# Fewer completion reports from TensorE in a graph-attention and expert kernel

## Chip, cores and metric

The kernel runs on one core of a Trainium2 chip. The metric is the device time of one execution in microseconds (us), as the median of several runs. Durations of single instructions and waits come from one profiled execution.

## What is computed

There are 3125 nodes with 256 features, and 53125 directed edges (25000 pairs in both directions and one loop per node), sorted by destination. The features are normalised, passed through two graph-attention layers, added back, normalised again, and passed through a mixture of 8 experts of which each node takes 2. Cut to what matters:

```python
def _gat(x, src, dst, W, a_src, a_dst, b, heads, ch, concat):
    h = (x @ W).reshape(n, heads, ch)
    es = (h * a_src).sum(-1)
    ed = (h * a_dst).sum(-1)
    e = leaky_relu(es[src] + ed[dst], 0.2)
    w = exp(e - segment_max(e, dst)[dst])
    alpha = w / segment_sum(w, dst)[dst]
    out = segment_sum(h[src] * alpha[:, :, None], dst)
    return (out.reshape(n, heads * ch) if concat else out.mean(axis=1)) + b

h = relu(layernorm(_gat(x, src, dst, W1, a1_src, a1_dst, b1, 4, 64, True)) * ln_g + ln_b)
x = x + _gat(h, src, dst, W2, a2_src, a2_dst, b2, 1, 256, False)
probs = softmax(xt @ Wr + br); top_p, top_idx = top_k(probs, 2)
h = gelu(einsum('end,edh->enh', xe, W1) + b1)      # 8 experts, 256 -> 1024
y = einsum('enh,ehd->end', h, W2) + b2             # 1024 -> 256
x = x + sum of the 2 chosen experts' y, weighted
```

## The kernel before, in words

The nodes form 25 tiles of 128 rows (`NT` = 25). Each attention layer handles some destination tiles as **dense** ones and the others as **edge** tiles. In a dense tile the attention weights of all 3125 sources against the tile's destinations are made as a matrix, multiplied by a count of edges, and TensorE (PE) multiplies it into the sources' features. In an edge tile only the edges that exist are handled: their source rows are gathered from HBM by GpSimd (POOL), weighted, and PE sums them by destination.

Every engine runs its own instruction stream, written out by hand, and waits on semaphores. An instruction with `.then_inc(s, n)` adds n to semaphore s when it is complete; this is called a **report** here. A waiting engine stands in `wait_ge(s, value)`, and all that is queued behind it on that engine stands with it.

- **Layer 1** (about 78 to 620 us): the dense tiles come in five blocks of 1, 3, 3, 3 and 3 tiles (`B1`), each block in 25 **dense steps**, 125 in all (`Q1`). A step has one matmul for each of the 4 heads (L1340), with a report to `s_mm` each. ScalarE (ACT) makes the step's scores ahead of it (L1058), and VectorE (DVE) multiplies them by the counts (L1946).
- **Window visits** stand between the heads' matmuls. They make the counts of the next blocks. A **window** is 16 destinations; it takes 3 visits of PE (L1194), each a product of two one-hot tables, `ohs` (a ring of 4 windows) and `ohk` (a ring of 8 visits), which DVE makes in `onehots` (L1684, L1688). There are 112 windows, so 336 visits, each with a report to `s_vis`. The 24 visits of the first tile come before layer 1. ACT copies a finished window out (`window_out`, L906).
- **Edge pairs** of layer 1: a pair covers 32 destinations and takes 5 visits of PE (`pair_visit1`, L1296; 4 small matmuls each), placed behind the 4 heads of a dense step, the fifth behind the fourth. Each visit reports to `s_pv`. 46 pairs are handled, in most of the program one in every second step. ACT copies out a finished pair (`pair_out`, L1022). Windows and pairs take turns in two PSUM banks, and `wait_bank` lets PE into a bank when the use before the last has been copied out.
- **Gathers**: POOL's `gather_rows` (L826) issues 5 indirect DMAs for a pair into one of 3 row slots (4 in layer 2). Each of the five waits for the visit of the pair that held the slot before. DVE's `pair_weights1` (L1848, L1867, L1871) makes the weights from the gathered rows.
- **Layer 2** (620 to 950 us): 175 dense steps (L1419), and 42 pairs in 21 **couples**; a couple takes 5 rounds, of 2 pairs each (`edge_pairs2`, L1389), and each round reports to `s_pv`. ACT makes scores (L1137) and the edges' exponents (L1126), DVE the weights (L1890 to L1892 and L2006).
- From 950 us on the nodes are sorted to their experts, and the experts' matmuls run until 1419 us (L1468, L1476). The change does not touch them.

ACT's stream in layer 1 is fixed: in step q it copies out what step q - 2 of PE finished, windows and pairs in PE's order, and then makes the scores of a later step. The scores go into a ring of 3 steps (`SLOTS1`), in layer 2 of 8 (`SLOTS2`).

Of the kernel before, what the change touches and what calls it, by code (L numbers as in the profile page):

```python
# [5 lines left out]
P = 128  # L6
N, D = 3125, 256
HEADS, CH = 4, 64
# [15 lines left out]
WIN = 16  # L24
# [90 lines left out]
def last_pair2(t):  # L115
    return last_pair(t) - SKIP
# [127 lines left out]
def build(nc, x, src, dst, g_w1, g_a1s, g_a1d, g_b1, g_lng, g_lnb, g_w2, g_a2s, g_a2d, g_b2,  # L244
# [19 lines left out]
    with ExitStack() as ctx:  # L264
# [348 lines left out]
            before = len(range(k, PAIRS, ROW_SLOTS[0])) if k < ROW_SLOTS[0] else 0  # L613
            return GL2[k], s_g[k], 16 * PAIR * (before + (n - PAIRS) // ROW_SLOTS[1] + 1)

        def visited(n, m):

            if n < PAIRS:
                return n * PAIR + m + 1
            return (PAIRS + (n - PAIRS) // 2 * 2) * PAIR + 2 * (m + 1)  # L620

        def pair_of(n):

# [165 lines left out]
        def _(pool):  # L789
# [30 lines left out]
            def gather_rows(n, table, width):  # L820
                to, s_in, _ = slot_of(n)
                m = pair_of(n)
                before = n - ROW_SLOTS[n >= PAIRS] if (n if n < PAIRS else n - PAIRS) >= ROW_SLOTS[n >= PAIRS] else -1
                for k in range(PAIR):
                    after(pool, s_pv, visited(before, k) if before >= 0 else 0)
                    pool.indirect_dma_start(to[:, k, 0:width], None, table,  # L826
                                            bass.IndirectOffsetOnAxis(idx_e[:, m * PAIR + k:m * PAIR + k + 1], 0)).then_inc(s_in, 16)

# [7 lines left out]
            pool.wait_ge(s_lk, 2)  # L836
            for n in range(PAIRS):
                gather_rows(n, rows1, T1W)
            pool.wait_ge(s_mm, Q1 * HEADS)
            pool.wait_ge(s_pv, PAIRS * PAIR)  # L840
            for par in range(2):
                pool.wait_ge(s_cst[par], 16 * sum(CB[b][1] for b in range(par, len(CB), 2)))
            pool.wait_ge(s_ht, 16 * NT)
# [45 lines left out]
        def _(act):  # L889
# [8 lines left out]
            def window_out(w):  # L898
                t = w // PER_TILE
                b = block_of(t)  # L900
                act.wait_ge(s_vis, (w + 1) * VISITS)
                if b >= 2 and w == CB[b][0] * PER_TILE:
                    act.wait_ge(s_a, (b - 1) * NT)
                    act.wait_ge(s_cst[b % 2], 16 * sum(CB[a][1] for a in range(b % 2, b - 1, 2)))
                i, wi = t - CB[b][0], w % PER_TILE
                act.activation(C1[b][:, :, i * P + wi * WIN:i * P + (wi + 1) * WIN],  # L906
                               bank_of(("window", w))[:, 0:KEYS].rearrange("p (h d) -> p h d", d=WIN), ACT.Copy).then_inc(s_cw, 1)
# [100 lines left out]
            def sums_out(b):  # L1008
                n = B1[b][1] * P
                after(act, s_tr, B1[b][0])  # L1010
                for h in range(HEADS):
                    act.wait_ge(s_mm, ((b + 1) * NT - 1) * HEADS + h + 1)
                    act.activation(OT[0:CH + 1, h, 0:n], bank[h][0:CH + 1, 0:n], ACT.Copy).then_inc(s_ot, 1)

            def pair_out(p):
                t, k = NE + p // (P // PW), p % (P // PW)
                i = (t - NE) % 2
                act.wait_ge(s_pv, (p + 1) * PAIR)
                if k == 0:
                    after(act, s_oe, t - NE - 1)  # L1020
                for h in range(HEADS):
                    ins = act.activation(XE[2 * WIN * k:2 * WIN * (k + 1), i, 0, h * (CH + 1):(h + 1) * (CH + 1)],  # L1022
                                         bank_of(("pair", p))[2 * WIN * h:2 * WIN * (h + 1), h * (CH + 1):(h + 1) * (CH + 1)], ACT.Copy)
                ins.then_inc(s_qd, 1)
# [27 lines left out]
            for b, (t0, k) in enumerate(B1):  # L1052
                if b:
                    act.wait_ge(s_vl, 16 * b)
                for s in range(NT):
                    after(act, s_mm, (q - SLOTS1 + 1) * HEADS)
                    for h in range(HEADS):
                        ins = act.activation(S1[q % SLOTS1][:, h * k * P:(h + 1) * k * P].rearrange("p (t n) -> p t n", n=P),  # L1058
                                             (vb1 if b else vb0)[:, 0:k, h, :], ACT.Copy, scale=u1[:, s, h:h + 1])
                    ins.then_inc(s_r, 1)  # L1060
                    if s == 1 and b > 0:
                        sums_out(b - 1)
                    for w, v, u in VISITS_AT.get(q - 2, ()):
                        if v == VISITS - 1:
                            window_out(w)
                    for p in PAIR1_AT.get(q - 2, ()):
                        pair_out(p)
                    if q == 8:
                        keys_out(1)
                    hooks1(q)  # L1070
                    q += 1
# [20 lines left out]
            def hooks2(q):  # L1092
                for g, i, t in tiles_at(G2, copy_of, q):
                    e = E2[t]
                    after(act, s_on, NE + e - 1)
                    if g.dense:
                        j = t // 2
                        act.wait_ge(s_mm, Q1 * HEADS + (j + 1) * NT)
                        sums = bank[(j % 2) * 2 + t % 2]
                    else:  # L1100
                        act.wait_ge(s_pv, visited(PAIRS + last_pair2(t), PAIR - 1))
                        sums = bank[4 + t % 2]
                    act.activation(XB[:, e % 2, 0, 0:W2T], sums[:, 0:W2T], ACT.Copy).then_inc(s_xb, 1)
                for g, i, t in tiles_at(G2, turn_of, q):
                    e = E2[t]
                    act.wait_ge(s_T, 2 * NT + e + 1)
                    after(act, s_H, 2 * NT + e - 3)
                    act.activation(xnT[:, e % 4, :, :], bank[6][:, 0:D].rearrange("p (k n) -> p k n", k=2), ACT.Copy).then_inc(s_TS, 1)
# [21 lines left out]
            for m in range(END2 + AHEAD_ACT):  # L1130
                if m < Q2:
                    j, s = divmod(m, NT)
                    k = B2[j][1]
                    if s == 0:
                        act.wait_ge(s_vbs, VB2[j] + 1)
                    after(act, s_mm, (Q1 * HEADS + m - SLOTS2 + 1) if m >= SLOTS2 else 0)
                    act.activation(S2[m % SLOTS2][:, 0:k * P], vb2[j % 2][:, 0:k * P], ACT.Relu,  # L1137
                                   scale=pu2[:, s, 0:1], bias=np2[:, s, 0:1]).then_inc(s_r, 1)
                for p in PAIR2_AT.get(m, ()):
                    exponents(p)  # L1140
                q2 = m - AHEAD_ACT
                if q2 in ROWS_AT:
                    rows_out(ROWS_OF[q2])
                hooks2(q2)
# [25 lines left out]
        def _(pe):  # L1170
# [18 lines left out]
            def visit(w, v, u):  # L1189
                if v == 0:  # L1190
                    wait_bank(("window", w))
                pe.wait_ge(s_oh, u + 1)
                lo, hi = REACH[v]
                pe.matmul(bank_of(("window", w))[:, 0:KEYS].rearrange("p (h d) -> p h d", d=WIN)[:, :, lo:hi], ohs[:, w % 4, v, :],  # L1194
                          ohk[:, u % 8, 0:NT * (hi - lo)].rearrange("p (h d) -> p h d", h=NT), start=(v == 0), stop=(v == VISITS - 1)).then_inc(s_vis, 1)

            def keys_T(g):
                pe.wait_ge(s_un, g + 1)
# [90 lines left out]
            def pair_visit1(p, m):  # L1289
# [4 lines left out]
                for h in range(HEADS):  # L1294
                    r, c = slice(h * PW, (h + 1) * PW), slice(h * (CH + 1), (h + 1) * (CH + 1))
                    ins = pe.matmul(sums[r, c], W1C[p % 2][m][:, r], slot_of(p)[0][:, m, c], start=(m == 0), stop=(m == PAIR - 1))  # L1296
                ins.then_inc(s_pv, 1)

            def hooks1(q):
                for g, i, t in tiles_at(G1, spread_of, q):  # L1300
# [26 lines left out]
            for b, (t0, kt) in enumerate(B1):  # L1327
                w_ = kt * P
                for s in range(NT):
# [3 lines left out]
                    for h in range(HEADS):  # L1333
# [3 lines left out]
                            pe.wait_ge(s_a, q + 1)  # L1337
                        if s == 0 and b:
                            pe.wait_ge(s_ot, (b - 1) * HEADS + h + 1)
                        pe.matmul(bank[h][0:CH + 1, 0:w_], slots[:, s, h * (CH + 1):(h + 1) * (CH + 1)], S1[q % SLOTS1][:, h * w_:(h + 1) * w_],  # L1340
                                  start=(s == 0), stop=(s == NT - 1)).then_inc(s_mm, 1)
                        for p in PAIR1_AT.get(q, ()):
                            pair_visit1(p, h)
                    if q == 6:
# [36 lines left out]
            def edge_pairs2(p):  # L1381
# [4 lines left out]
                for m in range(PAIR):  # L1386
                    for o in (p, p + 1):
                        k = o % (P // PW)
                        ins = pe.matmul(bank[4 + t % 2][k * PW:(k + 1) * PW, 0:W2T], W2[k][:, m, :], slot_of(PAIRS + o)[0][:, m, 0:W2T],  # L1389
                                        start=(m == 0), stop=(m == PAIR - 1))  # L1390
                    ins.then_inc(s_pv, 2)

            def hooks2(q):
                for g, i, t in tiles_at(G2, turn_of, q):
# [85 lines left out]
        def _(v):  # L1480
# [199 lines left out]

            def onehots(w, k, u):
                if k == 0:
                    after(v, s_vis, (w - 3) * VISITS)
                    v.tensor_tensor(ohs[:, w % 4, :, :], iota_b[:, :].unsqueeze(1).broadcast_to([P, VISITS, P]),  # L1684
                                    lo_s[:, w, :].unsqueeze(2).broadcast_to([P, VISITS, P]), ALU.is_equal)
                after(v, s_vis, u - 7)
                lo, hi = REACH[k]
                v.tensor_scalar(ohk[:, u % 8, 0:NT * (hi - lo)], iota_r[k][:, :], kk_s[:, k, w:w + 1], None, ALU.is_equal).then_inc(s_oh, 1)  # L1688

# [51 lines left out]
            def general_build(layer):  # L1741
# [14 lines left out]
                for of, at in ((s_i[:, :], slice(0, ROWS)), (glx[:, 0:LOOP_ROWS], slice(ROWS, ROWS + LOOP_ROWS))):  # L1756
# [3 lines left out]
                    at_once(v.tensor_scalar(pk[:, 0:k], of, 3, 0x1F0, ALU.logical_shift_right, ALU.bitwise_and), n + 3)  # L1760
                    at_once(v.tensor_copy(ghi_f[:, at], pk[:, 0:k]), n + 4)
                    n += 4
                v.wait_ge(s_vis, VISITS * DW if layer else N_FIRST)

                def onehots_of(jj):
                    for k in range(4):
# [89 lines left out]
            def pair_weights1(p):  # L1856
# [5 lines left out]
                v.wait_ge(s_in, there)  # L1862
                c = p // 2
                v.wait_ge(s_ve[c % 2], 16 * (c // 2 + 1))
                after(v, s_pv, (p - 1) * PAIR)
                w = W1[p % 2]
                link(v.tensor_tensor(w.rearrange("p (e h) d -> p e h d", h=HEADS),  # L1867
                                     g[:, :, W1T:T1W].unsqueeze(3).broadcast_to([P, PAIR, HEADS, SPANW]),
# [4 lines left out]
            def pair_weights2(p):  # L1873
                n = PAIRS + p
                t, k = ND + p // (P // PW), p % (P // PW)
                if p == 0:
                    v.wait_ge(s_mm, Q1 * HEADS)
                o = hits(n, False)
                if k == 0 and (t - ND) % 4 == 0:
                    v.wait_ge(s_vbs, ROWS_OF[EDGE_ROWS_AT[(t - ND) // 4]] + 1)  # L1880
                _, s_in, there = slot_of(n)
                v.wait_ge(s_in, there)
                v.wait_ge(s_pe, p + 1)
                after(v, s_pv, visited(n - P // PW, PAIR - 1) if p >= P // PW else 0)
                w = W2[k]

                def of_edge(a):
# [290 lines left out]
```

## Time and profile before

| | |
|---|---|
| median of 3 runs | 1423.06 us (1420.75, 1423.06, 1423.23) |
| profiled execution, its own time | 1421.01 us |
| span of its instructions | 1419.0 us |
| PE busy | 1180.3 us, 83% of the span, 7697 instructions |
| DVE busy | 852.0 us, 60%, 2522 |
| ACT busy | 699.1 us, 49%, 1859 |
| POOL busy | 698.5 us, 49%, 621 |
| gathers of edge rows (L826), on POOL | 402.5 us, 365 (and 94.7 us, 75, into slot `vbb`) |

The span runs from the first to the last instruction; the profiled execution takes 2.0 us more than its span. Busy times overlap. In a row of a timeline "[2.93 <-remote]" says that the engine stood idle for 2.93 us before that instruction, and what the profile holds to have ended it: an instruction of another engine, a DMA, "issue" when it finds no wait, and "remote" when the semaphore event of no instruction lies close to it. In the chain the same thing is called "another core or an unknown queue". "x4" counts instructions that stand one behind the other; a matmul of f32 values is recorded as several passes.

### The profile page before, as it was taken

To read this page: it belongs to the slowest core of one execution; us is meant where nothing else is said; L and a number is where in the kernel's file an instruction comes from. 1 tells how busy PE (TensorE), PEld (TensorE's weight loads), DVE (VectorE), ACT (ScalarE), POOL (GpSimd) and SP (SyncE) were. 2 spreads that over 40 slices of the span, in tenths; PEclk is the share of its full clock that TensorE was granted. 3 is DMA by queue.
4 is the path that set the end of the run, shared out by engine and by line. 5 is a ranking of instruction groups with operands and counts; after the bars stand their busy time and mean duration, and the time that the engine had idled before them with its cause. 6 is when DMAs were issued, how large, how long until landed. Compare 5 with 4: busy or idle time off the path is not lost.

```text
span 1419.0 us, 24470 instructions
## 1 busy us (share of the span) xinstructions
PE 1180.3 (83%) x7697; PEld 821.7 (58%) x7698; DVE 852.0 (60%) x2522; ACT 699.1 (49%) x1859; POOL 698.5 (49%) x621
## 2 busy tenths in 40 slices
PE   3777888988788989856777878682899999999997
PEld 2554333334333434444555556462799999999996
DVE  8699888888799787643675666587322222222222
ACT  3678566756566667632433334251434344334432
POOL 1003777666667662036665666630244555444544
PEclk9889999999999999967898899996899999999999
DMA  5236344634643561163454554533033332323221
GB/s 167 84 107 166 107 110 141 166 88 118 175 110 96 153 174 28 51 228 99 151 185 118 173 172 128 165 109 93 13 97 98 96 94 38 93 39 96 35 37 27
DMA packets 137150, 157.03 MB, mean 111 GB/s; under 512 B 58935, under 2 KB 116504, under 8 KB 137064
## 3 DMA queue, kind: packets, MB, share of 16 engines
q0 software_dynamic: 33616, 73.02, 21.1%
q1 hardware_dynamic: 102888, 82.42, 19.0%
q8 instruction: 44, 0.72, 0.2%
q10 hardware_dynamic: 560, 0.52, 0.1%
q14 instruction: 42, 0.34, 0.1%
HBM read 121.19 MB, written 35.52 MB: 110 GB/s over the span
## 4 chain that ended last, share of the span: by engine, by line
PE 46%; DVE 22%; issue 11%; ACT 10%; another core or an unknown queue 5%; DMA 4%; POOL 2%; DVEq 0%; POOLq 0%; ACTq 0%
PE bank L1468 12%; PE bank L1476 11%; PE bank L1419 8%; ACT ring_a L1058 6%; PE bank L1340 4%; DVE ring_a L1946 3%; PE bank L1389 3%; DVE ohk L1688 3%; POOL arena L826 2%; DVE ohs L1684 2%; DVE st L1541 2%; DMA out_x<-ring_a,si 2%; ACT XE L1022 1%; PE bank L1296 1%
## 5 line engine op out<-in xcount | busy, mean ns | idle before, releaser
L826 POOL DMA_INDIRECT arena<-rows,idx_e x365 | 402.5, 1103 | 325.1 <-issue 92.2
L1340 PE MATMUL bank<-ring_a,slots 128*65 128x384 f32 (+1 forms) x1000 | 352.6, 461 | 28.1 <-DVE ring_a L1946 23.5
L1058 ACT ACTIVATE ring_a<-vbb,slots 128x384 f32<-128x384 f32 x400 | 212.1, 605 | 5.7 <-DMA vbb<-v_rows 4.0
L1419 PE MATMUL bank<-h2t,ring_a 128*128 128x257 f32 x700 | 188.3, 415 | 30.6 <-issue 18.1
L1946 DVE SCALAR_TENSOR_TENSOR ring_a<-ring_a,arena 128x1536 f32<-128x1536 f32 (+1 forms) x125 | 192.0, 1538 | 32.9 <-ACT ring_a L1058 24.2
L1166 ACT ACTIVATE ring_a<-bank,cols 128x128 f32<-128x128 f32 x432 | 128.6, 370 | 160.2 <-PE bank L1468 160.0
L1340 PEld LDWEIGHTS bank<-ring_a,slots 128*65 128x65 f32 x1000 | 126.6, 143 | 106.4 <-issue 57.6
L1419 PEld LDWEIGHTS bank<-h2t,ring_a 128*128 128x128 f32 x700 | 138.6, 207 | 67.3 <-issue 29.5
L872 POOL DMA_INDIRECT gs<-gates,gk x54 | 51.2, 949 | 148.7 <-DVE gk L2098 135.3
L1468 PEld LDWEIGHTS bank<-ring_a,arena 128*128 128x128 f32 x1056 | 123.1, 192 | 1.7
L1468 PE MATMUL bank<-ring_a,arena 128*128 128x128 f32 x1056 | 123.2, 275 | 0.0
L1194 PE MATMUL bank<-ohk,ohs 128*128 128x400 bf16 x336 | 101.1, 307 | 23.3 <-ACT XE L1022 8.7
L1476 PE MATMUL bank<-arena,ring_a 128*128 128x256 f32 x528 | 119.4, 379 | 0.0
L826 POOL DMA_INDIRECT vbb<-rows,idx_e x75 | 94.7, 1263 | 41.8 <-PE bank L1296 26.2
L1137 ACT ACTIVATE ring_a<-vbb,np,pu 128x256 f32<-128x256 f32 x175 | 95.7, 590 | 39.4 <-remote 32.2
L2006 DVE SCALAR_TENSOR_TENSOR ring_a<-ring_a,p,arena 128x256 f32<-128x256 f32 x175 | 79.5, 480 | 57.5 <-ACT ring_a L1137 33.1
L2094 DVE TENSOR_SCALAR ring_a<-bank,cols 128x128 f32<-128x128 f32 x110 | 40.1, 406 | 121.2 <-PE bank L1451 107.6
L861 POOL DMA_INDIRECT ring_a<-xtab,gi x55 | 54.1, 985 | 108.4 <-DVE gi L2086 98.7
L1476 PEld LDWEIGHTS bank<-arena,ring_a 128*128 128x128 f32 x528 | 97.7, 190 | 11.9
L866 POOL DMA_INDIRECT out_x<-ring_a,si x55 | 89.5, 1627 | 21.1 <-issue 16.0
L2102 DVE TENSOR_TENSOR ring_a<-bank,vbb 128x256 f32<-128x256 f32 x54 | 22.9, 424 | 125.8 <-PE bank L1476 119.6
L1022 ACT ACTIVATE XE<-bank 32x65 f32<-32x65 f32 x184 | 39.7, 216 | 112.1 <-remote 49.7
(306 smaller groups left out, 1682.6 us busy)
## 6 DMA issues: line engine op xcount, KB each, us to landing
counts_all<-arena SPq DMA_DIRECT2D x14, 800.0 KB
arena<-counts_all SPq DMA_DIRECT2D x14, 800.0 KB
arena<-in_L_ffn_W SPq DMA_DIRECT2D x8, 1024.0 KB, 7.5
vbb<-v_pairs SPq DMA_DIRECT2D x23, 320.0 KB
arena<-rows,idx_e POOLq DMA_INDIRECT x365
XB<-general_sums SPq DMA_DIRECT2D x38, 130.0 KB
vbb<-in_L_ffn_W SPq DMA_DIRECT2D x4, 1024.0 KB
spare<-in_L_ffn_W SPq DMA_DIRECT2D x4, 1024.0 KB
```

Of the source, the lines that this page charges most:

```text
L826: pool.indirect_dma_start(to[:, k, 0:width], None, table, bass.IndirectOffsetOnAxis(idx_e[:, m * PAIR + k:m * PAIR + k + 1], 0)).then_inc( ...
L866: pool.indirect_dma_start(out, bass.IndirectOffsetOnAxis(si[:, 0:1], 0), ys, None, bounds_check=N - 1, oob_is_err=False, compute_op=ALU.ad ...
L1058: ins = act.activation(S1[q % SLOTS1][:, h * k * P:(h + 1) * k * P].rearrange("p (t n) -> p t n", n=P), (vb1 if b else vb0)[:, 0:k, h, :], ...
L1137: act.activation(S2[m % SLOTS2][:, 0:k * P], vb2[j % 2][:, 0:k * P], ACT.Relu, scale=pu2[:, s, 0:1], bias=np2[:, s, 0:1]).then_inc(s_r, 1)
L1166: act.activation(hid[:, f, :], bank[HB[f // 2]][:, (f % 2) * P:(f % 2 + 1) * P], ACT.Gelu, bias=cols[:, ds(e * FC + f, 1)]).then_inc(s_hg, 1)
L1194: pe.matmul(bank_of(("window", w))[:, 0:KEYS].rearrange("p (h d) -> p h d", d=WIN)[:, :, lo:hi], ohs[:, w % 4, v, :], ohk[:, u % 8, 0:NT * ...
L1340: pe.matmul(bank[h][0:CH + 1, 0:w_], slots[:, s, h * (CH + 1):(h + 1) * (CH + 1)], S1[q % SLOTS1][:, h * w_:(h + 1) * w_], start=(s == 0), ...
L1419: ins = pe.matmul(bank[(j % 2) * 2 + i][:, 0:W2T], S2[q2 % SLOTS2][:, i * P:(i + 1) * P], h2t[:, s, 0:W2T], start=(s == 0), stop=(s == NT ...
L1468: ins = pe.matmul(bank[HB[f // 2]][:, (f % 2) * P:(f % 2 + 1) * P], fw1[c][:, k, f * P:(f + 1) * P], xeT[:, k, :], start=(k == 0), stop=(k ...
L1476: ins = pe.matmul(bank[3][:, 0:D], hid[:, f, :], fw2[c][:, f, :], start=(f == 0), stop=(f == FC - 1))
L1946: v.scalar_tensor_tensor(a, a, 1.0, C1[b][:, s, 0:k * P].unsqueeze(1).broadcast_to([P, HEADS, k * P]), ALU.max, ALU.mult).then_inc(s_a, 1)
L2006: v.scalar_tensor_tensor(a, a, p2[:, s, 0:1], C2[j % 2][:, 0:k, s, :], ALU.add, ALU.mult).then_inc(s_a, 1)
```

## The change

The reports that nobody needs one by one are left out:

- `s_mm` in layer 1: the last head of a step reports, and in the last step of a block every head: 125 + 5 x 3 = 140 reports instead of 500.
- `s_vis`: the last of a window's 3 visits: 112 instead of 336.
- `s_pv`: in layer 1 the last of a pair's 5 visits, 46 instead of 230; in layer 2 the last of a couple's 5 rounds, 21 instead of 105.

That is 852 reports fewer. No instruction is added, removed or moved on any engine. Every wait on these semaphores is recounted (`visited`, `stepped`, `headed`). Where a wait asked for a report that no longer exists, it now waits for the next one that does. This happens in two places: `gather_rows`, where all five gathers now wait for the last visit of the pair (in layer 2: of the couple) that held the slot, and `onehots`, where the first `ohk` of a window waits one visit longer than it did and the third two visits longer.

```diff
-        def visited(n, m):
-            if n < PAIRS:
-                return n * PAIR + m + 1
-            return (PAIRS + (n - PAIRS) // 2 * 2) * PAIR + 2 * (m + 1)
+        def visited(n):
+            return n + 1 if n < PAIRS else PAIRS + (n - PAIRS) // 2 * 2 + 2
+        def stepped(q):
+            last = len([b for b in range(len(B1)) if (b + 1) * NT <= q])
+            return q + last * (HEADS - 1)
+        def headed(b, h):
+            return stepped((b + 1) * NT - 1) + h + 1
...
                 for k in range(PAIR):
-                    after(pool, s_pv, visited(before, k) if before >= 0 else 0)
+                    after(pool, s_pv, visited(before) if before >= 0 else 0)
                     pool.indirect_dma_start(to[:, k, 0:width], None, table,
...
             def window_out(w):
-                act.wait_ge(s_vis, (w + 1) * VISITS)
+                act.wait_ge(s_vis, w + 1)
...
                 for h in range(HEADS):
-                    act.wait_ge(s_mm, ((b + 1) * NT - 1) * HEADS + h + 1)
+                    act.wait_ge(s_mm, headed(b, h))
...
             def pair_out(p):
-                act.wait_ge(s_pv, (p + 1) * PAIR)
+                act.wait_ge(s_pv, p + 1)
...
-                    after(act, s_mm, (q - SLOTS1 + 1) * HEADS)
+                    after(act, s_mm, stepped(q - SLOTS1 + 1) if q >= SLOTS1 else 0)
...
-                        act.wait_ge(s_pv, visited(PAIRS + last_pair2(t), PAIR - 1))
+                        act.wait_ge(s_pv, visited(PAIRS + last_pair2(t)))
...
-                          ohk[:, u % 8, 0:NT * (hi - lo)].rearrange("p (h d) -> p h d", h=NT), start=(v == 0), stop=(v == VISITS - 1)).then_inc(s_vis, 1)
+                          ohk[:, u % 8, 0:NT * (hi - lo)].rearrange("p (h d) -> p h d", h=NT), start=(v == 0), stop=(v == VISITS - 1))
+                if v == VISITS - 1:
+                    ins.then_inc(s_vis, 1)
...
-                ins.then_inc(s_pv, 1)
+                if m == PAIR - 1:
+                    ins.then_inc(s_pv, 1)
...
-                                  start=(s == 0), stop=(s == NT - 1)).then_inc(s_mm, 1)
+                                        start=(s == 0), stop=(s == NT - 1))
+                        if s == NT - 1 or h == HEADS - 1:
+                            ins.then_inc(s_mm, 1)
...
                 for m in range(PAIR):
                     for o in (p, p + 1):
...
-                    ins.then_inc(s_pv, 2)
+                ins.then_inc(s_pv, 2)
...
             def onehots(w, k, u):
                 if k == 0:
-                    after(v, s_vis, (w - 3) * VISITS)
+                    after(v, s_vis, w - 3)
...
-                after(v, s_vis, u - 7)
+                after(v, s_vis, -(-(u - 7) // VISITS))
...
                 v.wait_ge(s_in, there)
-                after(v, s_pv, (p - 1) * PAIR)
+                after(v, s_pv, p - 1)
```

## Rows read from the trace of the kernel before

**Rows 1.** Busy time of each engine, x instructions, in layers 1 and 2.

```profile
core 0: us, PE busy (x) PEld busy (x) DVE busy (x) ACT busy (x) POOL busy (x), PEclk, DMA share, GB/s
130.00:565.00 435.00, 375.46 (x2938) 157.70 (x2939) 364.01 (x772) 286.62 (x706) 284.22 (x228) 0.97 0.47 127
...
620.00:950.00 330.00, 254.46 (x1246) 180.63 (x1246) 205.04 (x753) 121.48 (x308) 209.01 (x210) 0.88 0.49 147
```

**Rows 2.** Chain of waits, 130 to 600 us: shares; then start, us, what.

```profile
by line: ACT ring_a L1058 17.9%; PE bank L1340 12.1%; issue 11.2%; another core or an unknown queue 9.8%; DVE ring_a L1946 7.6%; DVE ohk L1688 4.5%; ACT XE L1022 4.1%; PE bank L1296 3.9%; ACT arena L906 2.9%; DVE ohs L1684 2.9%; PE bank L13
...
161.10 4.75 another core or an unknown queue
...
503.75 4.75 another core or an unknown queue
```

**Rows 3.** Timeline of layer 1, one pair: start, us, engine, line, [idle before <-releaser].

```profile
404.19 0.32 PE L1296 MATMUL bank<-arena,ring_a 128*32 128x65 f32 x8 [1.82 <-ACT arena L906]
...
404.82 1.55 POOL L826 DMA_INDIRECT arena<-rows,idx_e  x1 [2.87 <-PE bank L1296]
...
407.46 0.43 PE L1296 MATMUL bank<-arena,ring_a 128*32 128x65 f32 x16
...
409.48 0.90 ACT L1022 ACTIVATE XE<-bank 32x65 f32<-32x65 f32 x4 [2.93 <-remote]
```

**Rows 4.** Timeline: layer 1's last gather, and a pair after it.

```profile
539.86 1.69 POOL L826 DMA_INDIRECT arena<-rows,idx_e  x1 [0.30 <-issue]
...
552.14 0.43 PE L1296 MATMUL bank<-vbb,ring_a 128*32 128x65 f32 x16
...
552.64 0.90 ACT L1022 ACTIVATE XE<-bank 32x65 f32<-32x65 f32 x4 [1.59 <-PE bank L1296]
```

**Rows 5.** Waits, 130 to 565 us: waiting <- waited for: us in total, times, longest.

```profile
ACT XE L1022 <- remote: 49.7, 15, 4.8
POOL arena L826 <- PE bank L1296: 47.9, 45, 3.6
...
POOL vbb L826 <- PE bank L1296: 26.2, 24, 4.9
```

**Rows 6.** Two stretches of PE: a piece of the chain, a row of the timeline.

```profile
952.44 2.60 PE bank L1419 x12
...
1106.64 3.62 PE L1476 MATMUL bank<-arena,ring_a 128*128 128x256 f32 x16
```

**Rows 7.** Timeline: the last gather of pair 33, and DVE's weights of that pair.

```profile
431.38 1.02 POOL L826 DMA_INDIRECT arena<-rows,idx_e  x1 [0.30 <-issue]
...
438.18 0.48 DVE L1867 TENSOR_TENSOR ring_a<-arena,vbb 128x320 f32<-128x320 f32 x1
```

**Rows 8.** Timeline: DVE behind the first tile; one-hots and their visits in layer 1.

```profile
66.84 0.14 DVE L1705 MEMSET slots<- 128x100 f32 x1 [7.82 <-ACT slots L947]
...
255.17 0.70 DVE L1688 TENSOR_SCALAR ohk<-iota_r,kk_s 128x275 bf16<-128x275 f16 x2
...
256.65 0.26 PE L1194 MATMUL bank<-ohk,ohs 128*128 128x175 bf16 x1
```

**Rows 9.** Timeline of layer 2: a couple's visits on PE, first gathers of couples on POOL.

```profile
679.67 4.06 PE L1389 MATMUL bank<-arena,ring_a 128*32 128x257 f32 x20
...
681.03 0.95 POOL L826 DMA_INDIRECT arena<-rows,idx_e  x1 [5.12 <-PE bank L1389]
...
774.38 1.03 POOL L826 DMA_INDIRECT arena<-rows,idx_e  x1 [2.40 <-PE bank L1389]
...
789.27 0.95 POOL L826 DMA_INDIRECT arena<-rows,idx_e  x1 [2.22 <-remote]
...
926.72 1.13 POOL L826 DMA_INDIRECT arena<-rows,idx_e  x1 [2.55 <-PE bank L1389]
```

**Rows 10.** Waits of PE, 620 to 965 us, columns as in rows 5.

```profile
PE bank L1389 <- issue: 18.6, 23, 1.7
...
PE bank L1419 <- issue: 18.1, 18, 2.5
```

More of the change, by code:

```diff
@@ L838, in _ @@
                 gather_rows(n, rows1, T1W)
-            pool.wait_ge(s_mm, Q1 * HEADS)
-            pool.wait_ge(s_pv, PAIRS * PAIR)
+            pool.wait_ge(s_mm, stepped(Q1))
+            pool.wait_ge(s_pv, PAIRS)
             for par in range(2):
@@ L1097, in hooks2 @@
                         j = t // 2
-                        act.wait_ge(s_mm, Q1 * HEADS + (j + 1) * NT)
+                        act.wait_ge(s_mm, stepped(Q1) + (j + 1) * NT)
                         sums = bank[(j % 2) * 2 + t % 2]
                     else:
-                        act.wait_ge(s_pv, visited(PAIRS + last_pair2(t), PAIR - 1))
+                        act.wait_ge(s_pv, visited(PAIRS + last_pair2(t)))
                         sums = bank[4 + t % 2]
@@ L1135, in _ @@
                         act.wait_ge(s_vbs, VB2[j] + 1)
-                    after(act, s_mm, (Q1 * HEADS + m - SLOTS2 + 1) if m >= SLOTS2 else 0)
+                    after(act, s_mm, (stepped(Q1) + m - SLOTS2 + 1) if m >= SLOTS2 else 0)
                     act.activation(S2[m % SLOTS2][:, 0:k * P], vb2[j % 2][:, 0:k * P], ACT.Relu,
@@ L1193, in visit @@
                 lo, hi = REACH[v]
-                pe.matmul(bank_of(("window", w))[:, 0:KEYS].rearrange("p (h d) -> p h d", d=WIN)[:, :, lo:hi], ohs[:, w % 4, v, :],
-                          ohk[:, u % 8, 0:NT * (hi - lo)].rearrange("p (h d) -> p h d", h=NT), start=(v == 0), stop=(v == VISITS - 1)).then_inc(s_vis, 1)
+                ins = pe.matmul(bank_of(("window", w))[:, 0:KEYS].rearrange("p (h d) -> p h d", d=WIN)[:, :, lo:hi], ohs[:, w % 4, v, :],
+                          ohk[:, u % 8, 0:NT * (hi - lo)].rearrange("p (h d) -> p h d", h=NT), start=(v == 0), stop=(v == VISITS - 1))
+                if v == VISITS - 1:
+                    ins.then_inc(s_vis, 1)
             def keys_T(g):
@@ L1339, in _ @@
                             pe.wait_ge(s_ot, (b - 1) * HEADS + h + 1)
-                        pe.matmul(bank[h][0:CH + 1, 0:w_], slots[:, s, h * (CH + 1):(h + 1) * (CH + 1)], S1[q % SLOTS1][:, h * w_:(h + 1) * w_],
-                                  start=(s == 0), stop=(s == NT - 1)).then_inc(s_mm, 1)
+                        ins = pe.matmul(bank[h][0:CH + 1, 0:w_], slots[:, s, h * (CH + 1):(h + 1) * (CH + 1)], S1[q % SLOTS1][:, h * w_:(h + 1) * w_],
+                                        start=(s == 0), stop=(s == NT - 1))
+                        if s == NT - 1 or h == HEADS - 1:
+                            ins.then_inc(s_mm, 1)
                         for p in PAIR1_AT.get(q, ()):
@@ L1762, in general_build @@
                     n += 4
-                v.wait_ge(s_vis, VISITS * DW if layer else N_FIRST)
+                v.wait_ge(s_vis, DW if layer else N_FIRST // VISITS)
                 def onehots_of(jj):
@@ L1876, in pair_weights2 @@
                 if p == 0:
-                    v.wait_ge(s_mm, Q1 * HEADS)
+                    v.wait_ge(s_mm, stepped(Q1))
                 o = hits(n, False)
@@ L1883, in pair_weights2 @@
                 v.wait_ge(s_pe, p + 1)
-                after(v, s_pv, visited(n - P // PW, PAIR - 1) if p >= P // PW else 0)
+                after(v, s_pv, visited(n - P // PW) if p >= P // PW else 0)
                 w = W2[k]
```

## The prediction, made before the changed kernel was run

> **What bounds the kernel now.** I read the busy times by stage first [rows 1], then the chain of waits [rows 2], then timelines of single pairs [rows 3, 4], and last the tables of waits. In layer 1 (130 to 565 us) PE is busy for 375 of 435 us and DVE for 364, so the two are nearly level, and ACT (287) and POOL (284) have room [rows 1]. The chain there goes from ACT's scores (17.9%) to PE's dense steps and DVE, with 9.8% of 470 us, some 46 us, put down to "another core or an unknown queue" [rows 2]. There is one core, so the reader should ask what these pieces are. They are ACT standing before `pair_out`: the first begins at 161.10 and the last at 503.75, 13 pieces of over 2.6 us, 43.8 us in all [rows 2]. One pair shows how they arise. Its last visit ends at 407.46 + 0.43 = 407.89, but ACT starts to copy at 409.48, 1.59 us later, and had been idle for 2.93 us [rows 3]. After the last gather of the layer (539.86) another pair ends at 552.57 and ACT starts at 552.64, 0.07 us later [rows 4]. The visits, the copy and the wait are the same; what differs is that POOL is issuing gathers in the first case. I conclude that reports of PE land late while POOL issues gathers. The waits of this kind are 15 of the 46 pairs, 49.7 us of idle ACT [rows 5]; measured like the pair above, their reports are 1.57 to 4.79 us late. ACT's stream is fixed, so the scores that PE needs next stand behind such a report.
>
> In layer 2 PE is busy for 254 of 330 us [rows 1], and POOL starts a couple's ten gathers every 14.9 us in the middle of it (774.38, 789.27, nine such starts up to 893.24), after an idle 2.2 to 2.4 us each [rows 9]: there POOL paces PE.
>
> **The change part by part.** The sum is made against the profiled execution, 1421.0 us, which lies 0.14% under the median of 1423.06 and inside the runs' range.
>
> *The reports themselves.* 852 disappear. In layer 2, twelve passes with three reports among them take 2.60 us, 0.217 each; in the experts, sixteen passes with one report take 3.62, 0.226 each, tail included [rows 6]. A report costs PE's stream nothing that these rows show: 0. The Trainium skill ("TensorE: Matmul & The Clock Gate", Part 3, The cost: per-tile semaphore tail) says that increments serialize at about 26.3 ns each; by it the change would save 852 x 26.3 ns = 22.4 us if every one lay on the path, an estimate, and the time would be near 1399. The rows do not agree with that for PE's own pace.
>
> *Layer 1, `pair_out`.* Before, POOL starts the next burst of gathers at 404.82, 0.31 us after the pair's first visit (404.19 + 0.32), and so the burst is in full run (five gathers of 284.22 / 228 = 1.25 us with 0.30 between, 7.7 us [rows 1, 4]) when the fifth visit reports at 407.89 [rows 3]. After, the burst waits for the fifth visit's report, so it cannot delay it. It also has fewer reports ahead of it. The 13 late pairs on the chain had reports late by 31 us altogether (1.6 us in six of them, 2.1 to 4.8 in the rest). The ends are 0 and -31. I take half, **-15**: DVE and PE have only 71 and 60 us of idle time in the whole stage [rows 1], so what ACT no longer waits for will partly turn into waits for DVE; and the 46 pairs come 435 / 46 = 9.5 us apart while a burst fills 7.7 of these, so a late burst can still meet the next pair's last report. What is late next is DVE's multiplication.
>
> *Layer 1, gathers.* POOL starts a burst some 3.4 us later (407.89 + 0.31 against 404.82) [rows 3]. POOL's idle waits for these slots are 47.9 and 26.2 us, so it has room to catch up [rows 5]. Of the pairs with three slots in full use, pair 33 is the tightest: its last gather ends at 431.38 + 1.02 = 432.40 and its weights start at 438.18, 5.8 us later [rows 7]. The delay fits into that: **0**. If the cover goes, a late pair stops DVE, and PE with it; were that so for one pair in ten, five pairs at 3.4 us, the other end would be +17.
>
> *One-hots.* The third table of a window waits two visits longer. At 255.17 DVE makes two tables of which the second, at about 255.4, would now wait for a visit that ends at 256.65 + 0.26 = 256.91, so 1.5 us [rows 8]. Five windows show such a case by the trace, 3.5 us in all; the others have the visit behind them. In the first tile the waits are up to 2.6 us, but DVE then idles for 7.82 us at 66.84 [rows 8], which covers them. Between 0 and +3.5 I take **+1**, as DVE has slack in the dense steps nearest to it. Queued behind each are DVE's multiplication of the step and PE's.
>
> *Layer 2, gathers.* Where POOL stands ready before the couple is done, it now waits for all five rounds. At 679.67 a couple's visits start and last 4.06 us, to 683.73; POOL started at 681.03, after the first round, and would start 2.9 us later [rows 9]. Five couples are like this, from 681.03 to 926.72: 2.9, 0.8, 1.7, 2.0 and 0.7 us, 8 us in all. Most have over 5 us between the gathers' end and the weights. Between 0 and +8 I take **+2**, nearer to the covered end; the last couple has little behind it.
>
> *Layer 2, PE's own stalls.* PE stands before couples and dense steps for 18.6 and 18.1 us in waits that the profile calls "issue" [rows 10]; many come when long runs of reports are outstanding. With 84 fewer of them some should go. Ends 0 and -21: nine paced couples with some 2.3 us of POOL's idle each are what can be gained where POOL sets the pace [rows 9]. I take **-2**, near zero, because a couple's one report is needed at the same point as before, and the dense steps still report one by one.
>
> Everything else (`s_mm` waits, `window_out`, ACT's copies, the weights' waits) waits for the same instruction as before: 0. Sum: 1421.0 - 15 + 1 + 0 + 2 - 2 = **1407.0 us**.
>
> **The rivals.**
>
> *A, nothing comes of it (about 1421, chance 0.17).* Reports are not on the path, or ACT's gain is taken by DVE, which is as busy as PE [rows 1]. For it: reports cost nothing in PE's stream [rows 6]. Against: the 13 pieces stand on the chain itself [rows 2]. The Trainium skill ("VectorE: DVE Perf Modes", The DRAIN you can't avoid) reports that 8 copies with a semaphore after each took the same 13.88 us as with one at the end; no row here shows VectorE in this respect. That the change does not act at all (reports late for a reason apart from their number and from the burst) has a chance of 0.02, with the same time.
>
> *B, slower: layer 2's restart becomes the bound (about 1430, chance 0.16).* POOL paces nine couples [rows 9]. If the report of the whole couple is not there when a burst ends, each next burst is later by four rounds, 4/5 of some 2.3 us, 1.9 us. Nine such are 17 us, with the 8 of the five couples +25, so 1421 - 15 + 1 + 25 - 2 = 1430. It decides from the point where a couple's visits end after POOL's burst. Against: POOL idles for 2.2 us or more at those starts, more than the visits seem to need [rows 9].
>
> *C, more gain (about 1385, chance 0.20).* Fewer reports outstanding also free PE in layer 2: -21 of the 36.7 us [rows 10], so 1421 - 15 - 21 = 1385. For it: PE's stalls have no other cause that the profile names. Against: POOL's pace.
>
> **How the numbers follow.** The forecast has 0.45, A 0.17, no action 0.02, B 0.16 and C 0.20. What a measurement of this kernel can tell from no change is about 0.2%, 2.8 us. Faster by more: nearly all of the forecast, C and a little of A, 0.66. Within: A and no action, less that little, 0.16. Slower: B and the ends of the forecast, 0.18. The forecast's own range is 1398 to 1416. The range that should hold 8 in 10 reaches into C and towards B: 1385 to 1427.
>
> **What would show it.** Right: ACT's waits before `pair_out` called "remote" fall from 49.7 us to below 20 and the chain's "unknown queue" share in layer 1 with them; POOL's bursts start 0.3 us behind the fifth visit; DVE's busy share of layer 1 rises; layer 2 keeps its 14.9 us per couple. Wrong: the reports are as late as before though fewer (A); the couples' period in layer 2 grows to 16 us or more (B) or shrinks to 13 (C); or DVE begins to wait for gathered rows in layer 1.

## The result

The changed kernel took 1402.83 us (median of 10 runs, 1399.18 to 1409.16) beside 1424.25 us for the kernel before (10 runs, 1420.75 to 1436.22): a ratio of 0.984, 95% interval 0.981 to 0.987. Timed again in a later session it took 1407.63 us beside 1418.52 us, 0.994 (0.991 to 0.997). Both are faster; the two sizes are 1.6% and 0.6%, and their intervals do not meet. Of the difference, 5.7 us lie in the kernel before, which was faster in the last session (its medians were 1424 to 1426 in the earlier ones), and 4.8 us in the changed kernel. So versions are compared below by the ratio within one session, and a difference of less than 1% between sessions is not read as an effect.

The profiled execution of the changed kernel took 1405.12 us (span 1403.1), 15.9 us less than that of the kernel before. Where the time went is read from the first and the last start of the dense steps' matmuls. These are the views of two lines of the kernel before, one for each layer; the words "78.3 to 598.1" are the two starts in layer 1:

```profile
L1340 PE MATMUL bank<-ring_a,slots x1000: 270/486/903, 78.3 to 598.1; 128*65 128x384 f32 x133, 128*65 128x128 f32 x34
...
L1419 PE MATMUL bank<-h2t,ring_a x700: 377/380/797, 626.1 to 963.3; 128*128 128x257 f32 x175
```

and the same of the changed kernel, whose line numbers are 7 to 12 higher:

```profile
L1350 PE MATMUL bank<-ring_a,slots x1000: 270/486/903, 77.4 to 590.1; 128*65 128x384 f32 x133, 128*65 128x128 f32 x34
...
L1431 PE MATMUL bank<-h2t,ring_a x700: 377/380/797, 617.6 to 947.1; 128*128 128x257 f32 x175
```

Layer 1 fell from 519.8 to 512.7 us. Layer 2's dense steps took 337.2 us and now take 329.5. So 7.1 us came from layer 1, 7.7 from layer 2, and the experts' time did not change. The reader should notice that half of the gain lies where the forecast had a net of nothing (+2 and -2).

Layer 1 of the changed kernel, columns as in [rows 1]:

```profile
130.00:555.00 425.00, 373.44 (x2929) 156.51 (x2928) 361.11 (x767) 286.13 (x700) 293.93 (x227) 0.96 0.48 129
```

DVE is now busy for 85.0% of layer 1 (361.11 / 425) against 83.7%, and PE for 87.9% against 86.3%.

The waits of the changed kernel in layer 1, columns as in [rows 5]:

```profile
ACT XE L1029 <- PE bank L1305: 50.0, 28, 3.0
...
POOL arena L833 <- PE bank L1305: 33.9, 22, 5.6
...
POOL vbb L833 <- PE bank L1305: 18.7, 11, 7.1
...
ACT XE L1029 <- remote: 14.3, 4, 4.7
DVE ring_a L1879 <- DMA arena<-rows,idx_e: 12.8, 7, 2.7
```

ACT's remote waits fell from 49.7 us in 15 to 14.3 us in 4. Together with the waits that are put down to PE's visits it is a fall from 94.4 us (49.7 and 44.7) to 64.3, less than the word "remote" alone shows. POOL's idle time before gathers fell (47.9 and 26.2 to 33.9 and 18.7), as it starts later, and DVE now waits for gathered rows for 12.8 us. One pair shows the new order, as [rows 3] did the old:

```profile
401.82 0.43 PE L1305 MATMUL bank<-arena,ring_a 128*32 128x65 f32 x16
402.86 0.91 ACT L1029 ACTIVATE XE<-bank 32x65 f32<-32x65 f32 x4 [1.24 <-PE bank L1305]
403.09 0.95 POOL L833 DMA_INDIRECT arena<-rows,idx_e  x1 [0.80 <-PE bank L1305]
```

The last visit ends at 402.25, ACT copies 0.61 us later (before, 1.59), and POOL starts its burst behind that report, 0.84 us behind the visit. The burst before it had issued until 402.29: the report still came while gathers ran, but at their end.

The chain from 130 to 590 us, shares by line:

```profile
by line: PE bank L1350 25.1%; issue 10.7%; ACT ring_a L1065 9.0%; PE bank L1305 7.0%; DVE ring_a L1958 5.9%; POOL arena L833 4.0%; PE bank L1201 4.0%; DVE ohk L1700 3.7%; PE bank L1333 2.9%; ACT XE L1029 2.8%; DMA arena<-rows,idx_e 2.7%; an
```

PE's dense steps rose from 12.1% of the chain to 25.1%, ACT's scores fell from 17.9% to 9.0%, and the "unknown queue" (9.8% before) is no longer among the shares shown. PE's dense steps now have the largest share. Among the shares shown are now transfers of gathered rows, 2.7%: they are 12.5 us of this chain in three pieces, against 3.5 us in one before.

In layer 2 the chain shows the other half. First the kernel before, 640 to 690 us, then the changed kernel, 632 to 682:

```profile
by line: PE bank L1419 40.7%; issue 33.0%; PE bank L1389 14.5%; PE bank L1368 4.3%; DVE ring_a L2006 2.7%; ACT ring_a L1137 1.2%; DVE orow L1978 0.7%; DVE ring_a L1891 0.6%; DVE hit L1853 0.6%; DVE ring_a L1890 0.5%; PE bank L1399 0.5%; DVE
```

```profile
by line: POOL arena L833 48.9%; issue 19.8%; another core or an unknown queue 9.9%; DMA arena<-rows,idx_e 9.2%; DVE ring_a L2018 2.7%; DVE slots L1993 2.0%; DVE st L1553 1.7%; DVE orow L1990 1.3%; DVE ring_a L1902 0.7%; DVE rden L1992 0.7%;
```

Before, a third of this piece of the chain is PE standing without a wait that the profile names, and single matmuls came one by one while POOL issued its burst, until 675.91:

```profile
672.54 0.37 PE L1368 MATMUL bank<-ident,v 128*128 128x128 f32 x1 [1.75 <-issue]
...
675.39 0.59 PE L1419 MATMUL bank<-h2t,ring_a 128*128 128x257 f32 x1 [2.48 <-issue]
```

The couple's visits came late through that (679.67), and POOL, waiting for them, stood for 5.12 us instead of some 2.3 [rows 9]. Such breaks stand three times in POOL's rhythm before (5.12, 6.08 and 6.18 us) and once in this execution of the changed kernel; a second execution has two (5.63 and 10.69 us).

```profile
822.01 1.03 POOL L833 DMA_INDIRECT arena<-rows,idx_e  x1 [5.61 <-PE bank L1401]
...
836.93 0.95 POOL L833 DMA_INDIRECT arena<-rows,idx_e  x1 [2.25 <-remote]
```

The period from couple to couple is still 14.9 us where no break stands. With the breaks, 18 periods lasted 276.3 us before (650.42 to 926.72) and the same 18 take 269.25 in the changed kernel (642.18 to 911.43); the difference, 7.05, is nearly all of layer 2's 7.7.

### The profile page after: what moved, and what is told of

It reads as the page before. It is cut to its first block, busy times and chain, and to the rows that moved or that the text cites. A ratio compares the mean times of both kernels' runs of the same rounds, so it can differ in the third digit from the quotient of the medians.

```text
span 1403.1 us, 24470 instructions
## 1 busy us (share of the span) xinstructions
PE 1177.9 (84%) x7697; PEld 825.1 (59%) x7698; DVE 850.3 (61%) x2522; ACT 701.3 (50%) x1859; POOL 711.0 (51%) x621
## 4 chain that ended last, share of the span: by engine, by line
PE 48%; DVE 20%; issue 11%; POOL 8%; ACT 5%; DMA 5%; another core or an unknown queue 2%; POOLq 0%; DVEq 0%; ACTq 0%
PE bank L1480 12%; PE bank L1488 12%; PE bank L1350 8%; POOL arena L833 8%; PE bank L1431 5%; ACT ring_a L1065 3%; DVE ring_a L1958 3%; DVE ohk L1700 2%; PE bank L1305 2%; DMA arena<-rows,idx_e 2%; DVE ohs L1696 2%; DMA out_x<-ring_a,si 2%; DVE st L1553 1%; PE bank L1201 1%
## 5 line engine op out<-in xcount | busy, mean ns | idle before, releaser
L833 POOL DMA_INDIRECT arena<-rows,idx_e x365 | 412.1, 1129 | 300.1 <-issue 97.5
L1431 PE MATMUL bank<-h2t,ring_a 128*128 128x257 f32 x700 | 197.3, 428 | 47.0 <-issue 28.6
L1431 PEld LDWEIGHTS bank<-h2t,ring_a 128*128 128x128 f32 x700 | 142.2, 213 | 85.2 <-issue 42.8
```

Source lines behind the costliest of these rows:

```text
L833: pool.indirect_dma_start(to[:, k, 0:width], None, table, bass.IndirectOffsetOnAxis(idx_e[:, m * PAIR + k:m * PAIR + k + 1], 0)).then_inc( ...
L1431: ins = pe.matmul(bank[(j % 2) * 2 + i][:, 0:W2T], S2[q2 % SLOTS2][:, i * P:(i + 1) * P], h2t[:, s, 0:W2T], start=(s == 0), stop=(s == NT ...
```

## The experiments

The change does two things at once: it leaves out reports, and by that it makes the gathers start later. The theories on record set one against the other. Each kernel is the one before, or the changed one where that is said, with the edit shown; waits that are only recounted for it are left out of the cuts.

**One part at a time** (one session, kernel before 1426.19 us). Pairs of layer 1 only:

```diff
-                return n * PAIR + m + 1
+                return n + 1
...
-                ins.then_inc(s_pv, 1)
+                if m == PAIR - 1:
+                    ins.then_inc(s_pv, 1)
```

> The kernel before with one part of the change alone: in layer 1 a pair reports once, at its fifth visit, and its slot's five gathers wait for that (184 reports fewer of the 852). Theory T (the last report was late because POOL's burst of gathers started behind the first visit's report): this part alone brings the gain of layer 1, ratio to before 0.988 to 0.993, ACT's remote waits in front of its pair copies fall from 49.7 us to under 20. Rival N (what counts is the number of reports, whichever they are): 184 of 852 is a fifth, so a fifth of the gain of 1.6%, ratio 0.997, and the remote waits stay over 40 us.

Measured: 0.991 (0.988 to 0.994); remote waits 12.9 us in 4. Theory T held.

Gathers of layer 1 late, no report left out:

```diff
-                    after(pool, s_pv, visited(before, k) if before >= 0 else 0)
+                    after(pool, s_pv, visited(before, PAIR - 1 if n < PAIRS else k) if before >= 0 else 0)
```

> The kernel before with all its reports, but the five gathers of a pair in layer 1 wait for the fifth visit of the pair that held the slot, as in the change. No report is left out. Theory T: ratio 0.988 to 0.994, as only the burst's place counts. Rival N: no report fewer, so no gain, and POOL 3.4 us later per pair: ratio 1.000 to 1.005.

Measured: 0.989 (0.985 to 0.993). The waits of this kernel, all 230 pair reports kept:

```profile
ACT XE L1022 <- PE bank L1296: 51.4, 28, 2.8
ACT XE L1022 <- remote: 17.0, 5, 4.7
```

That is close to the changed kernel's 50.0 and 14.3. In layer 1 the whole gain comes from one operand of a POOL wait.

Couples of layer 2 only:

```diff
-            return (PAIRS + (n - PAIRS) // 2 * 2) * PAIR + 2 * (m + 1)
+            return PAIRS * PAIR + (n - PAIRS) // 2 * 2 + 2
...
-                    ins.then_inc(s_pv, 2)
+                ins.then_inc(s_pv, 2)
```

> The kernel before with the layer-2 part alone: a couple of pairs reports once instead of five times, and the gathers wait for the whole couple. Theory T as put on record: nothing to gain where POOL paces, ratio 0.998 to 1.003, the couples' period stays 14.9 us. Rival L2 (by the profiles, 7.7 of the 15.9 us were saved in layer 2, between its first dense step and its last): ratio 0.993 to 0.996. Rival N: 84 of 852 reports, ratio 0.998.

Measured: 0.992 (0.989 to 0.995). Theory T fell here: layer 2 gains about as much as layer 1, a little more than rival L2 had it.

Heads and windows only (the hunks of the diff on `s_mm` and `s_vis`):

```diff
+                if v == VISITS - 1:
+                    ins.then_inc(s_vis, 1)
...
+                        if s == NT - 1 or h == HEADS - 1:
+                            ins.then_inc(s_mm, 1)
```

> The kernel before with the other part alone: dense steps of layer 1 report once per step and windows once per window (584 of the 852 reports fewer); pairs and couples report at every visit, and the gathers wait visit by visit as before. Theory T: the first visit's report still starts the burst, so little is gained, ratio 0.997 to 1.001. Rival N: 584 of 852 is over two thirds of the reports, ratio 0.989, with ACT's remote waits down to some 20 us.

Measured: 1.0006 (0.998 to 1.004). 584 reports fewer, with the one-hots' later waits that go with them, are worth nothing that can be measured. ACT's remote waits stay at 42.7 us in 13. Rival N fell.

**Layer 2's cause, and two attempts at more** (a second session, kernel before 1425.84 us). Gathers of layer 2 late, no report left out:

```diff
-                    after(pool, s_pv, visited(before, k) if before >= 0 else 0)
+                    after(pool, s_pv, visited(before, k if n < PAIRS else PAIR - 1) if before >= 0 else 0)
```

> The kernel before with all its reports, but in layer 2 the gathers wait for the last round of the couple that held the slot, as in the change. Theory L (layer 2 gains by fewer reports outstanding, so that PE runs on during POOL's gathers): nothing is gained without leaving reports out, ratio 0.998 to 1.004, and three breaks of 5 us or more in POOL's 14.9 us rhythm stay, as in the kernel before. Rival P (as in layer 1, only the place of the burst counts): ratio 0.990 to 0.995 as with the reports left out (0.9921), one such break.

Measured: 0.994 (0.992 to 0.997), and one break of over 5 us. Theory L fell, rival P held. In the chain from 640 to 690 us POOL's gathers lead with 66.8%, as in the changed kernel.

The changed kernel with a second report per pair, so that POOL starts sooner:

```diff
-                if m == PAIR - 1:
+                if m in (2, PAIR - 1):
                     ins.then_inc(s_pv, 1)
...
-            return n + 1 if n < PAIRS else PAIRS + (n - PAIRS) // 2 * 2 + 2
+            return 2 * n + (1 if k <= 2 else 2) if n < PAIRS else 2 * PAIRS + (n - PAIRS) // 2 * 2 + 2
```

> The changed kernel, but a pair in layer 1 reports at its third and its fifth visit, and the slot's first three gathers wait for the third: POOL starts 1.1 us sooner (in the kernel before 404.82, here 407.05 by that pair's visits, in the change 408.20). Theory T with its cost (half of the gain is lost as DVE waits for gathered rows, 13.6 us in the change against 2.6 before): those waits fall to about 8 us, remote waits of ACT stay under 20 us, ratio to before 0.978 to 0.984. Rival E (any burst that starts ahead of the last report delays it): remote waits go back to 40 us or more, ratio 0.986 to 0.992.

Measured: 0.988 (0.985 to 0.992). The waits that Theory T names went as it said, and further:

```profile
ACT XE L1029 <- PE bank L1305: 64.9, 34, 3.5
...
ACT XE L1029 <- remote: 6.8, 2, 4.0
...
DVE ring_a L1879 <- DMA arena<-rows,idx_e: 2.8, 3, 1.8
```

The time did not follow; it lies in rival E's range. ACT's waits put down to PE's visits grew (64.9 us against 50.0). Rival E's remote waits did not come, at least not under that name; the last experiment takes this up.

The changed kernel with fewer reports in layer 2:

```diff
-                    ins.then_inc(s_mm, 1)
+                    if s % 2 or s == NT - 1:
+                        ins.then_inc(s_mm, 1)
```

> The changed kernel, and the 175 dense steps of layer 2 report every second step only (84 reports fewer; a step's score slot is waited for up to one step longer, in a ring of 8). Theory L: PE's idle time of the kind issue in layer 2 falls further from its 47 us (28.6 before dense steps alone) and the time by 2 to 8 us, ratio to before 0.978 to 0.983. Rival P: the number is without effect, ratio 0.982 to 0.987, PE's issue waits unchanged.

Measured: 0.986 (0.983 to 0.990), as rival P had it; PE's issue waits before dense steps were 26.7 us, against 28.6.

> The last two together: two reports per pair in layer 1 and every second step in layer 2. If both theories hold, their gains add: ratio to before 0.973 to 0.980. If neither does, 0.985 to 0.992.

Measured: 0.991 (0.987 to 0.994), by its own profile slower in layer 1 (521.6 us) and not in layer 2 (328.3 us). Nothing adds.

**The change beside its copies** (a third session, kernel before 1418.52 us).

> The changed kernel once more, beside the next three on one chip. Ratio to before 0.981 to 0.988, as when it was first timed.

Measured: 0.994 (0.991 to 0.997), outside what was expected.

All gathers late, all 852 reports kept:

```diff
-                    after(pool, s_pv, visited(before, k) if before >= 0 else 0)
+                    after(pool, s_pv, visited(before, PAIR - 1) if before >= 0 else 0)
```

> The kernel before with every one of its reports, but all gathers of both layers wait for the last visit of the pair or couple that held the slot. Theory P (what the change gains, it gains by where POOL's bursts start, in both layers, and not by the number of reports): ratio 0.981 to 0.988, the same as the change beside it. Rival S (the number counts for part of it, in layer 2): slower than the change by 0.2 to 0.4%, ratio 0.986 to 0.991.

Measured: 0.990 (0.987 to 0.993), 1405.47 us beside the change's 1407.63. One operand does all that the change does; the interval overlaps with the change's, and nothing shows of the loss of 0.2 to 0.4% that rival S had. (Both theories' ranges were set from the first session, in which the change itself had gained more.)

Layer 1 without gathers behind the first three pairs:

```diff
-            for n in range(PAIRS):
+            for n in range(ROW_SLOTS[0]):
                 gather_rows(n, rows1, T1W)
```

> The kernel before without its gathers of layer 1 behind the first three pairs (the other 43 pairs read the rows of those three again); reports and everything else as before. If POOL's gathers are what delays PE's reports, ACT starts each pair's copy 0.07 us behind the last visit wherever it stands ready, the remote waits vanish from 49.7 us, and layer 1 (from its first dense matmul to its last) falls from 520 us to 500 to 512. If PE's own backlog of reports delays them, waits and time stay: over 40 us and 515 to 525.

Measured: 0.972 (0.967 to 0.978). No remote wait in front of the pairs' copies is left, 34 of 46 copies start 0.07 or 0.08 us behind the last visit (5 in the kernel before), and layer 1 takes 488.2 us, less than was expected:

```profile
L1340 PE MATMUL bank<-ring_a,slots x1000: 270/486/903, 77.7 to 565.9; 128*65 128x384 f32 x133, 128*65 128x128 f32 x34
...
519.92 0.43 PE L1296 MATMUL bank<-vbb,ring_a 128*32 128x65 f32 x16
520.42 0.90 ACT L1022 ACTIVATE XE<-bank 32x65 f32<-32x65 f32 x4 [1.31 <-PE bank L1296]
```

So the gathers are what delays the reports. The experiment takes POOL's issuing and the gathers' traffic away together and cannot say which of the two.

> The kernel with two reports per pair once more, now beside the change itself. In its first run DVE's waits for gathered rows fell from 13.6 us to 3.0, but not the time. If these waits cost nothing, its ratio is that of the change within 0.3%; if they cost, it is 0.3 to 0.8% below the change.

Measured: 0.994 (0.991 to 0.997), the change's own ratio. By the expectation DVE's waits for gathered rows then cost nothing, but that does not follow, because a second thing differs. With two reports a burst starts behind the third visit, and so ahead of the fifth's report. One pair of its first execution:

```profile
475.45 0.43 PE L1305 MATMUL bank<-arena,ring_a 128*32 128x65 f32 x16
...
477.12 0.90 ACT L1029 ACTIVATE XE<-bank 32x65 f32<-32x65 f32 x4 [2.31 <-PE bank L1305]
```

The visit ends at 475.88 and ACT copies 1.24 us later, so this report was late too, but the profile names the visit and not "remote". In these traces the name changes with the delay: up to 1.52 us it is PE's visit, from 1.53 us on it is "remote". Counted by the delay, the copies that ACT, standing idle, began more than 1 us behind the last visit are 20 of 46 in the kernel before, 11 and 8 in two executions of the change, 18 and 18 in two executions with two reports, and none without gathers (waits named after DVE are left out). On the chain from 130 to 590 us, transfers of gathered rows have 12.5 and 14.4 us in the change and 4.4 and 3.4 with two reports; the "unknown queue" has 11.4 and 9.2 us in the change and 14.7 and 25.3 with two reports. One delay was traded for the other, and rival E was right in part.

All profiles together, by where the gathers start (us from first to last start of the dense matmuls; the kernel with heads and windows alone is left out, as its profiled execution, 1441.02 us, was the longest of its 12):

| | gathers at each visit | gathers late |
|---|---|---|
| layer 1 | 519.8, 525.1, 522.8; mean 522.6 | 512.7, 509.5, 515.4, 512.4, 513.9, 513.4; mean 512.9 |
| layer 2 | 337.2, 338.1, 333.5, 327.6; mean 334.1 | 329.5, 332.8, 327.6, 331.8, 326.6, 328.2, 325.7, 332.4, 328.3; mean 329.2 |

Of the late ones, those with all their reports (512.4 and 513.9 in layer 1, 331.8 and 326.6 in layer 2) lie within the range of the others. Layer 1 with two reports per pair took 514.5, 516.2 and 521.6. In layer 1 the two columns of the table do not overlap. In layer 2 they do: the 327.6 is the kernel without gathers in layer 1, whose gathers in layer 2 start at each visit. That layer 2 gains by late gathers therefore rests on the two ratios, 0.992 and 0.994; something else also moves its time, and no run here isolates it.

## Why the prediction was right, and where it was not

*Reports cost PE nothing (0).* Right: 584 fewer gave 1.0006. The Trainium skill ("TensorE: Matmul & The Clock Gate", Part 3, The cost: per-tile semaphore tail) has 26.3 ns for each increment in the tail behind a pack of small matmuls; were every increment here on the path, that would be about 15 us (584 x 26.3 ns, an estimate). The measurement shows none of it in a stream like this one.

*Layer 1, `pair_out` (-15).* The mechanism was right, that a burst started by the first visit's report delays the last one; the late gathers alone show it. The size was too large by the profiles: layer 1 gave 7.1 us in the two profiles and 9.7 in the means above. (The whole time of the kernel with only these gathers moved fell by 14.6 us, but its layer 2 had also become shorter, 333.5 us for 337.2.) The other reason that the step gave, fewer reports ahead, was wrong. The 15 late reports were an undercount, as they are only those with the name "remote": 20 were over 1 us late, of which 11 and 8 were left in two executions of the change. Of the remote waits that ACT lost (35.4 us), part came back as waits for the visits (44.7 to 50.0 us) and the chain moved onto PE's dense matmuls.

*Layer 1, gathers (0).* This step failed: the cover was thinner than stated. DVE's waits for gathered rows rose from 2.6 to 12.8 us, which the prediction had named as a sign of being wrong, and transfers of gathered rows went from 3.5 to 12.5 us of the chain. The largest piece stands at 270 us, far from pair 33, which the prediction took for the tightest. What these waits cost alone is open, as the kernel with two reports took them away and brought late reports back.

*One-hots (+1).* The term is too small to be told from nothing; heads and windows alone, which holds it, came out at 1.0006.

*Layer 2, gathers (+2).* This step failed, in its sign. I priced POOL's later start as a delay and asked only which couples had slack. Starting later gains 0.6 to 0.8% instead, with all reports kept as with fewer. The likely way is the lateness found in layer 1: a burst of ten gathers that starts behind the first round meets the reports of the other four and of the steps behind them, PE stands, and the next couple comes late. That way is argued and not shown. Two of three breaks went in the profiles compared, but other kernels whose couples are gathered at each visit have two, one and one, and late ones from none to two.

*PE's stalls (-2), and rival C.* PE's issue waits before couples and dense steps fell from 36.7 us to 32.7 in the change, and to 35.8 with all reports kept and all gathers late. No part of the number of reports shows: the late gathers with all reports gained the same, and fewer reports in the dense steps gained nothing. What was gained in layer 2 belongs to the start of the bursts.

*Rival A* fell with the result. *Rival B* fell: POOL's period stayed 14.9 us. (POOL's idle times at the nine starts, given as 2.2 to 2.4 us, run from 1.73 to 2.64.) So the total, 1407 for 1402.83 to 1407.63, came out of a gain in layer 1 that was priced too high and a gain in layer 2 that was priced as a cost. That the two made up for each other is luck.

Open: by what way a gather delays a report of PE, and what holds the rest of layer 1. Without gathers it takes 488.2 us, 24.5 less than in the changed kernel; the late reports are gone there and DVE's waits for rows are back at 2.6 us, and what each is worth is not separated. No version that computes the whole result is clearly faster than the change.

## What to carry to other kernels

Where an engine's reports arrive late, ask what else is issuing at that moment, and whether one of the reports itself sets it off: moving one wait's operand gave all that 852 fewer reports gave. A resource freed at the first possible moment is not always freed at the best one. A name that a profile gives to a wait can change with the length of the wait, so a delay is better measured from the end of the work to the start of what stood waiting. And a mechanism found in one stage should be tried on every stage that has the same parts, before a later start there is booked as a delay.

## What the runs showed of the hardware

ACT acted on a report of PE 0.07 or 0.08 us behind the matmul's end in 34 of 46 pairs when no gathers ran. While POOL issued indirect DMAs it acted more than 1 us behind it in 20 of 46 pairs, and up to 4.79 us. Reports left out of PE's stream gained nothing that could be measured (584 fewer, 1.0006). In layer 2 of the kernel before, PE stood for 1.75 and 2.48 us before single matmuls while POOL's burst ran, with no wait of its own in the profile; whether late reports are the reason is open.
